# Moving the second batch's statistics, power, normalisation and three transpositions to earlier slots of a software pipeline

### What does this kernel compute?

```python
def layernorm(x, w, b):
    mu = jnp.mean(x, axis=-1, keepdims=True)
    var = jnp.var(x, axis=-1, keepdims=True)
    return (x - mu) * jax.lax.rsqrt(var + EPS) * w + b
...
b, n, _ = latents.shape          # 32, 64, 128
s = context.shape[1]             # 1601
lat = layernorm(latents, ln_l_w, ln_l_b)
ctx = layernorm(context, ln_c_w, ln_c_b)
q = (lat @ Wq).reshape(b, n, H, D).transpose(0, 2, 1, 3)    # 16 heads of 64
kv = ctx @ Wkv
...
attn = jnp.einsum('bhnd,bhsd->bhns', q, k) * scale
attn = jnp.clip(attn, -11.0, 11.0)
attn = jax.nn.softmax(attn, axis=-1)
out = jnp.einsum('bhns,bhsd->bhnd', attn, v)
out = out.transpose(0, 2, 1, 3).reshape(b, n, INNER)
return out @ Wo + bo
...
x = x + _L0_xattn_ref(_layernorm(x, axis=-1), ctx_1024, ...)
x = x + _L0_attn_ref(_layernorm(x, axis=-1), ...)
x = x + _L0_ffn_ref(_layernorm(x, axis=-1), ...)
```

### What does the change do?

The steady iterations get new tables of slots; the first iteration has tables of its own. The second batch's statistics move from slots 12 to 14, 18 and 19 to slots 9 to 11, 13 and 14, their aggregation from slot 20 to 14. GpSimd's power is split from the normalisation and stands in slot 14; the normalisation moves from slots 20, 21, 23 and 24 to 17, 18, 20 and 21. The first batch's four rounds of transpositions move from slots 14 to 17 to slots 11, 14, 16 and 16, and the product `qp1` of slot 11 goes to `bank_a`, since `bank_b` holds the first round there. In the first iteration `qp1` goes to slot 12 and the second batch's normalisation to slots 19, 20, 22 and 23, with its power in 18. No computation is added or left out.

```diff
--- before.py
+++ after.py
@@ -54,37 +54,45 @@
 
 
 XT1_SLOTS = (3, 4, 5, 6)
-XT0_SLOTS = (14, 15, 16, 17)
+XT0_SLOTS = (11, 14, 16, 16)
 XT0_BANK_A = (2,)
 Z_SLOT = 7
 QP_SLOTS = (9, 11, 22, 23)
-QP_BANK_A = (3,)
+QP_BANK_A = (1, 3)
 
 A_FRONT = [(10, "y"), (12, "h1t"), (13, "q0"), (14, "k"), (15, "v"), (20, "s0")]
 B_FRONT = [(13, "q1"), (20, "s1")]
 A_BACK = [(0, "pt0"), (2, "pv0"), (4, "wo"), (7, "xht"), (8, "ul")]
 B_BACK = [(1, "pt1"), (2, "pv1"), (10, "hot"), (12, "w2")]
 B_TILES = [(slot, f"xt1_{r}") for r, slot in enumerate(XT1_SLOTS)]
-A_PREP = ([(slot, f"xt0_{r}") for r, slot in enumerate(XT0_SLOTS) if r in XT0_BANK_A]
-          + [(slot, f"qp{r}") for r, slot in enumerate(QP_SLOTS) if r in QP_BANK_A])
-B_PREP = ([(Z_SLOT, "zt")] + [(slot, f"xt0_{r}") for r, slot in enumerate(XT0_SLOTS) if r not in XT0_BANK_A]
-          + [(slot, f"qp{r}") for r, slot in enumerate(QP_SLOTS) if r not in QP_BANK_A])
+
+def prep_uses(xt0_slots, qp_slots):
+    a = ([(slot, f"xt0_{r}") for r, slot in enumerate(xt0_slots) if r in XT0_BANK_A]
+         + [(slot, f"qp{r}") for r, slot in enumerate(qp_slots) if r in QP_BANK_A])
+    b = ([(Z_SLOT, "zt")] + [(slot, f"xt0_{r}") for r, slot in enumerate(xt0_slots) if r not in XT0_BANK_A]
+         + [(slot, f"qp{r}") for r, slot in enumerate(qp_slots) if r not in QP_BANK_A])
+    return a, b
+
+
 
 STATS0 = {0: (0, 3), 1: (3, 4), 4: (4, 8), 6: (8, 10), 7: (10, 13)}
-STATS1 = {12: (0, 2), 13: (2, 5), 14: (5, 8), 18: (8, 10), 19: (10, 13)}
-AGGR0, AGGR1 = 8, 20
+STATS1 = {9: (0, 3), 10: (3, 5), 11: (5, 7), 13: (7, 10), 14: (10, 13)}
+AGGR0, AGGR1 = 8, 14
 
 SIDE_FIRST = (1, 16)
-NORM0, NORM1 = (9, 10, 12, 13), (20, 21, 23, 24)
+NORM0, NORM1 = (9, 10, 12, 13), (17, 18, 20, 21)
 
 
 A_FIRST = ([(3, "wv0"), (5, "n0"), (6, "n2"), (7, "b1")] + [(slot, f"xt1_{r}") for r, slot in enumerate((8, 9, 10, 11))])
 B_FIRST = [(3, "wv1"), (5, "n1"), (6, "n3")]
 FIRST_XT1_SLOTS = (8, 9, 10, 11)
+FIRST_XT0_SLOTS = (14, 15, 16, 17)
+FIRST_QP_SLOTS = (9, 12, 22, 23)
 FIRST_STATS0 = {6: (0, 4), 7: (4, 8), 8: (8, 13)}
 FIRST_STATS1 = {14: (0, 3), 15: (3, 6), 16: (6, 9), 17: (9, 13)}
 FIRST_AGGR0, FIRST_AGGR1 = 9, 18
 FIRST_NORM0 = (10, 11, 12, 13)
+FIRST_NORM1 = (19, 20, 22, 23)
 
 
 def columns(table):
@@ -109,7 +117,11 @@
         self.stats1 = FIRST_STATS1 if self.first else STATS1
         self.aggr0 = FIRST_AGGR0 if self.first else AGGR0
         self.aggr1 = FIRST_AGGR1 if self.first else AGGR1
+        self.xt0_slots = FIRST_XT0_SLOTS if self.first else XT0_SLOTS
+        self.qp_slots = FIRST_QP_SLOTS if self.first else QP_SLOTS
+        A_PREP, B_PREP = prep_uses(self.xt0_slots, self.qp_slots)
         self.norm0 = FIRST_NORM0 if self.first else NORM0
+        self.norm1 = FIRST_NORM1 if self.first else NORM1
         self.order_a, self.base_a = self.uses(A_FIRST, [(back, A_BACK, 2, PAIRS), (front, A_FRONT, 1, PAIRS), (prep, A_PREP, 0, PAIRS - 1)])
         self.order_b, self.base_b = self.uses(B_FIRST, [(back, B_BACK, 2, PAIRS), (front, B_FRONT, 1, PAIRS),
                                                         (tiles and not self.first, B_TILES, 1, PAIRS - 1), (prep, B_PREP, 0, PAIRS - 1)])
@@ -215,6 +227,9 @@
         def tiles_of(r):
             return range(4 * r, min(4 * r + 4, TILES))
 
+        def rounds_at(it, i):
+            return [k for k, slot in enumerate(it.xt0_slots) if slot == i]
+
         def since(count, start):
 
             return not isinstance(count, int) or count > start
@@ -294,13 +309,17 @@
         def normalise(pool, B, b, part, first=0):
 
             if part == first:
-                at = 4 * first
-                pool.wait_ge(stats_ready, B + 1)
-                nc.gpsimd.tensor_tensor(rstd[:, at:TILES], var_eps[:, at:TILES], neg_half[:, at:TILES], ALU.pow).then_inc(rstd_ready, 1)
-                nc.gpsimd.memset(ctx[b][:, at:TILES, 0:1], 1.0)
+                if b == 0 or isinstance(B, int) and B == 1:
+                    deviations(pool, B, b, first)
                 pool.wait_ge(rstd_ready, B + 1)
                 settle(pool)
             normalise_tiles(b, part)
+
+        def deviations(pool, B, b, first=0):
+            at = 4 * first
+            pool.wait_ge(stats_ready, B + 1)
+            nc.gpsimd.tensor_tensor(rstd[:, at:TILES], var_eps[:, at:TILES], neg_half[:, at:TILES], ALU.pow).then_inc(rstd_ready, 1)
+            nc.gpsimd.memset(ctx[b][:, at:TILES, 0:1], 1.0)
 
         xh_hi = [sb(f"xh_hi{i}", [128, TILES, DIM], f32r) for i in range(2)]
         xh_lo = [sb(f"xh_lo{i}", [128, TILES, DIM], f32r) for i in range(2)]
@@ -678,12 +697,14 @@
                             pool.wait_ge(rope_pool_step, 2 * r + 2)
                             pool.wait_ge(rope_dve_step, 2 * r + 1)
                             nc.gpsimd.tensor_tensor(odd, rope[2], rope[3], ALU.add).then_inc(rope_odd_ready, 1)
+                        if it.prep and i == (18 if it.first else 14):
+                            deviations(pool, 2 * n + 1, 1)
                         if it.prep and i in it.norm0:
                             normalise(pool, 2 * n, 0, it.norm0.index(i))
                         if it.tiles and p < LAST and i == 20:
                             divide_out(2 * p, 0)
-                        if it.prep and i in NORM1:
-                            normalise(pool, 2 * n + 1, 1, NORM1.index(i))
+                        if it.prep and i in it.norm1:
+                            normalise(pool, 2 * n + 1, 1, it.norm1.index(i))
 
                 def start():
                     for b in range(2):
@@ -845,8 +866,8 @@
                         nc.scalar.copy(logits[:, :], bank_a[:, 2 * PT:2 * PT + EXPERTS]).then_inc(logits_ready, 1)
                         nc.scalar.activation(hidden[:, 0, :], bank_a[:, 0:PT], ACT.Gelu, bias=b1c[:, 0:1])
                         nc.scalar.activation(hidden[:, 1, :], bank_a[:, PT:2 * PT], ACT.Gelu, bias=b1c[:, 1:2]).then_inc(a_drained, 1)
-                    if it.prep and i - 1 in QP_SLOTS:
-                        k = QP_SLOTS.index(i - 1)
+                    if it.prep and i - 1 in it.qp_slots:
+                        k = it.qp_slots.index(i - 1)
                         ps, filled, _, count = bank(it, f"qp{k}")
                         act.wait_ge(filled, count)
                         nc.scalar.copy(by_head(q_hi[1 - it.parity], k),
@@ -872,9 +893,9 @@
                             last = nc.scalar.copy(v_diag[on, :, :, on],
                                                   bank_a[on, :].rearrange("p (b k two d) -> p b k two d", b=2, k=2, two=2)[:, :, :, half, :])
                         last.then_inc(a_drained, 1)
-                    if it.prep and i - 1 in XT0_SLOTS:
-                        k = XT0_SLOTS.index(i - 1)
-                        high_t(it, f"xt0_{k}", 2 * n, 0, k)
+                    for k in rounds_at(it, i - 1):
+                        if it.prep:
+                            high_t(it, f"xt0_{k}", 2 * n, 0, k)
                     if it.front and i == 19:
                         act.wait_ge(rope_even_ready, r + 1)
                         act.wait_ge(rope_odd_ready, r + 1)
@@ -1012,11 +1033,11 @@
                     if it.tiles and i - 1 in it.xt1_slots:
                         k = it.xt1_slots.index(i - 1)
                         low_t(it, f"xt1_{k}", 2 * p + 1, 1, k)
-                    if it.prep and i - 1 in XT0_SLOTS:
-                        k = XT0_SLOTS.index(i - 1)
-                        low_t(it, f"xt0_{k}", 2 * n, 0, k)
-                    if it.prep and i - 1 in QP_SLOTS:
-                        k = QP_SLOTS.index(i - 1)
+                    for k in rounds_at(it, i - 1):
+                        if it.prep:
+                            low_t(it, f"xt0_{k}", 2 * n, 0, k)
+                    if it.prep and i - 1 in it.qp_slots:
+                        k = it.qp_slots.index(i - 1)
                         ps, _, drained, _ = bank(it, f"qp{k}")
                         dve.wait_ge(q_hi_ready, n * 4 + k + 1)
                         nc.vector.tensor_tensor(by_head(q_lo[1 - it.parity], k),
@@ -1547,11 +1568,11 @@
                             use_b(it, "zt")
                             pe.wait_ge(z_ready, n + 1)
                             nc.tensor.transpose(bank_b[:, 0:PT], zf[:, :], ident).then_inc(b_filled, 1)
-                        if it.prep and i in XT0_SLOTS:
-                            k = XT0_SLOTS.index(i)
-                            transpose_context(it, f"xt0_{k}", 2 * n, 0, k)
-                        if it.prep and i in QP_SLOTS:
-                            k = QP_SLOTS.index(i)
+                        for k in rounds_at(it, i):
+                            if it.prep:
+                                transpose_context(it, f"xt0_{k}", 2 * n, 0, k)
+                        if it.prep and i in it.qp_slots:
+                            k = it.qp_slots.index(i)
                             ps, filled, drained, count = bank(it, f"qp{k}")
```

### Where does the old version spend its time?

One profiled execution on the slowest core, in us unless ns is written; L12 is line 12 of the kernel. 1 busy time (PEld: TensorE's weight loads), 2 busy tenths in 40 slices (PEclk: granted clock), 3 DMA queues, 4 the chain that ended last, 5 costly groups with the idle time before them and its releaser, 6 DMA issues.

```text
span 1583.7 us, 23572 instructions
## 1 busy us (share of the span) xinstructions
PE 1541.9 (97%) x8246; PEld 1266.4 (80%) x8246; DVE 1365.8 (86%) x2617; ACT 1144.7 (72%) x1483; POOL 743.9 (47%) x708
## 2 busy tenths in 40 slices
PE   7999999999999999999999999999999999999996
PEld 6878788787878878888787887878788788887875
DVE  6888998979889798897989989798897988979785
ACT  5676787777777777777767777777777777777663
POOL 4554533555444555434556335654345554444212
PEclk9999999999999999999999999999999999999998
DMA  3111110011110011110111100111100111100000
GB/s 129 59 38 35 38 35 17 24 36 39 35 40 20 18 38 35 40 35 2 39 37 38 35 23 18 37 39 35 40 14 24 38 35 40 35 3 16 17 1 4
DMA packets 21111, 50.79 MB, mean 32 GB/s; under 512 B 4185, under 2 KB 12674, under 8 KB 20610
## 3 DMA queue, kind: packets, MB, share of 16 engines
q1 hardware_dynamic: 20994, 49.29, 9.2%
HBM read 47.98 MB, written 1.17 MB: 31 GB/s over the span
## 4 chain that ended last, share of the span: by engine, by line
PE 66%; DVE 26%; issue 3%; ACT 3%; DMA 0%; POOL 0%; ACTq 0%; POOLq 0%; DVEq 0%
PE out_ps L1369 25%; PE score_ps L1369 24%; DVE p_lo L971 10%; DVE expo L1238 4%; PE bank_a L1592 3%; DVE xh_lo L996 2%; PE bank_b L1445 2%; PE bank_b L1559 2%; PE bank_a L1642 2%; DVE xt_lo L990 1%; PE bank_a L1568 1%; DVE att L1199 1%; DVE att L1191 1%; DVE att_max L1197 1%; DVE mean_var L263 1%
## 5 line engine op out<-in xcount | busy, mean ns | idle before, releaser
L895 ACT ACTIVATE expo<-score_ps 128x1024 f32<-128x1024 f32 (+1 forms) x416 | 427.7, 1028 | 242.0 <-PE score_ps L1369 238.2
L971 DVE TENSOR_TENSOR p_lo<-expo,p_hi 128x1024 fp32r<-128x1024 f32 (+1 forms) x416 | 540.9, 1300 | 12.7 <-ACT p_hi L783 12.3
L783 ACT CAST p_hi<-expo 128x1024 fp32r<-128x1024 f32 (+1 forms) x416 | 434.5, 1045 | 64.9 <-DVE expo L1238 47.4
L1238 DVE TENSOR_SCALAR expo<-expo 128x1024 f32<-128x1024 f32 (+1 forms) x416 | 334.3, 804 | 89.2 <-ACT expo L895 89.1
L290 POOL TENSOR_SCALAR ctx<-ctx,neg_mean,rstd 128x127 f32<-128x127 f32 (+1 forms) x416 | 357.3, 873 | 3.7
L1369 PE MATMUL score_ps<-q_hi,xt_hi 128*128 128x512 f32 x830 | 285.8, 425 | 0.0
L1369 PE MATMUL out_ps<-p_hi,xh_hi 128*128 128x512 f32 (+1 forms) x832 | 268.0, 403 | 17.0 <-DVE p_lo L971 14.1
L1369 PE MATMUL score_ps<-q_lo,xt_hi 128*128 128x512 f32 x830 | 259.1, 393 | 0.0
L1369 PE MATMUL out_ps<-p_lo,xh_hi 128*128 128x512 f32 (+1 forms) x832 | 258.2, 391 | 0.0
L1369 PE MATMUL out_ps<-p_hi,xh_lo 128*128 128x512 f32 (+1 forms) x832 | 257.6, 391 | 0.0
L1369 PE MATMUL score_ps<-q_hi,xt_lo 128*128 128x512 f32 x830 | 257.6, 391 | 0.0
(11 more groups left out here) (314 smaller groups left out, 1919.4 us busy)
## 6 DMA issues: line engine op xcount, KB each, us to landing
ctx<-in_ctx SPq DMA_DIRECT2D x32, 768.0 KB
shared<-recip_row SPq DMA_DIRECT2D x30, 512.0 KB, 3.6
kept_sb<-in_kept SPq DMA_DIRECT2D x1, 1412.0 KB, 5.6
shared<-in_project SPq DMA_DIRECT2D x1, 1090.0 KB, 4.9
ctx<-in_ctx SPq DMA_DIRECT2D x32, 32.5 KB
xq<-in_x SPq DMA_DIRECT2D x16, 64.0 KB, 4.0
kept_sb<-in_values SPq DMA_DIRECT2D x1, 1024.0 KB, 8.8
res<-in_x SPq DMA_DIRECT2D x16, 64.0 KB, 3.7
```

Source lines behind the costliest of these rows:

```text
L783: nc.scalar.copy(p_hi[i % P_BUFFERS][0:m, :], e_buffer(parity, i)[0:m, :]).then_inc(p_hi_ready, 1)
L895: nc.scalar.activation(e_buffer(it.parity, i)[0:m, :], score_ps[i % 2][0:m, :], ACT.Exp).then_inc(exp_ready, 1)
L971: nc.vector.tensor_tensor(p_lo[k][0:m, :], e_buffer(parity, i)[0:m, :], p_hi[k][0:m, :].bitcast(f32), ALU.subtract).then_inc(p_lo_ready, 1)
L1238: nc.vector.tensor_scalar(e, e, float(np.exp(-CLIP)), float(np.exp(CLIP)), ALU.max, ALU.min).then_inc(clipped, 1)
```

### How fast was the old version?

| | |
|---|---|
| Time, median of 3 runs | 1587.26 us (1586.8 to 1587.63) |
| Profiled execution, own time | 1585.48 us |
| Its span | 1583.7 us |
| Mean granted TensorE clock | 0.996 |
| TensorE (PE) busy | 1541.9 us, 97% |
| VectorE (DVE) busy | 1365.8 us, 86% |
| ScalarE (ACT) busy | 1144.7 us, 72% |
| GpSimd (POOL) busy | 743.9 us, 47% |
| Chain that ended last, by engine | PE 66%; DVE 26%; ACT 3%; issue 3% |

### What was expected?

The prediction took TensorE, busy for 97% of the span, to bound the kernel. Waits of 14.1 us less some 4 that stay gave 1587.3 - 10 = 1577.3 us; it predicted 1577.5 us, range 1571.5 to 1585.5 us.

### Faster or slower?

The kernel now needs 0.74% less time.

The changed kernel took 1575.06 us (median; 1574.72 to 1575.56 in 4 runs) against 1587.03 us for the kernel before beside it (1585.93 to 1587.63). The ratio is 0.9926, 95% interval 0.9908 to 0.9943: 12.0 us faster. The profiled span fell from 1583.7 to 1573.3 us, with a granted TensorE clock of 0.996 in both. Of these 10.4 us, 7.4 came out of TensorE's busy time (1541.9 us before, 1534.5 after) and 3.0 out of its idle time, although its instructions are the same.

The account below looks back on a forecast made before the run.

Parts of the forecast that it names:

- VectorE bounds slots 16 to 22: Slots 16 to 22: the chain runs through VectorE without a pause, ending in a short TensorE wait for p_lo, 0.9 us an iteration.
- the work finds room in slots 9 to 14: Slots 9 to 14: VectorE waits for ScalarE there; its 1.80 us idle before slot 14's clip is room for the aggregation.
- the ceiling of the gain: Whole span: all TensorE waits for p_lo, 14.1 us in 31 times, are the most the change can gain.
- GpSimd's collisions with VectorE move but are not added: GpSimd's power and normalisation come earlier; their collisions with VectorE only change place, with no cost counted.
- its strongest way to a slower kernel: Slot 12's two drains and slot 14's power: TensorE waits 0.3 us more in 15 iterations, about 1592 us; slower 0.08.
- the transpositions take 0.69 us out of VectorE's stretch: Slots 16 to 22: a transposition's residue of 0.69 us leaves VectorE's stretch, part of 2.36 us removed an iteration.
- A small wait from the doubled drain of slot 12: Slots 12 and 17: doubled drains hand both banks back in one slot, giving new small waits within the 4 us.
- The sum: Whole kernel: 14.1 us of waits less some 4 us that stay gives 10 us less, 1587.3 - 10 = 1577.3 us.
- The term of 4 us that was to stay: Waits expected to remain: the head, the first iteration and new small waits from doubled drains, some 4 us together.

### Why was the prediction right in its number, and where two of its steps missed?

**The main cause.** The kernel is faster because VectorE's statistics and aggregation for the second batch left slots 18 to 20, where VectorE worked without a pause and TensorE, up to slot 24, was held up behind its low parts of the exponentials (`p_lo`), for slots 9 to 14, where VectorE had idle time. With this part alone the kernel took 1567.4 us against 1586.3 us, 18.9 us faster. In its trace the stretch from slot 21 to 24 falls from 13.90 to 12.88 us and the one after it from 20.09 to 19.78 us; 1.33 us in 14 iterations are 18.6 us. The whole change brought 12.0 us, because its other parts came to a loss in sum: GpSimd's power (the variance raised to -1/2) in slot 14 takes back what the transpositions give and more.

**That VectorE bounds slots 16 to 22 and that its work there is worth moving** was right. The chain of waits ran through VectorE from 742.2 to 770.2 us of the profiled span; after the change its share of the chain is 8% and not 26%, and the waits for `p_lo` fell from 14.1 to 1.3 us.

**That the work finds room in slots 9 to 14** was right for VectorE. With the statistics alone, slots 4 to 15 took 44.72 us, exactly as before, and the clip of slot 14 still had idle time before it (0.44 us).

**That TensorE's recorded waits for `p_lo`, 14.1 us, are the ceiling of the gain** was wrong. With statistics and transpositions moved and GpSimd's work left where it was, the kernel took 1562.7 us, 23.5 us faster. TensorE's instructions are the same, yet its busy time fell from 1541.9 to 1531.0 us, 10.9 us, and its idle time (span less busy) from 41.8 to 30.1 us, 11.7 us. Nearly half of the lost time stood inside records that count as busy: of the 10.9 us, 6.7 us were in one group, the first matmuls behind `p_lo` (`out_ps<-p_hi,xh_hi`, 268.0 us before and 261.3 us then). The trace of the kernel before has a row that hints at it, the same wait on the side of the weight loads (total us, times, longest):

```profile
PEld out_ps L1369 <- DVE p_lo L971: 41.8, 74, 1.0
```

It fell to 3.0 us in 4 times. Not all of such a wait is lost, since weight loads and matmuls overlap: in the kernel before they are busy for 80% and 97% of the same span. The Trainium skill, "Perfetto Trace Analysis", section "Identifying the Most-Contended Engine", calls matmul busy time a poor measure of the distance to the roofline and takes MFU (the matmul work done against the peak) and the busy share of weight loads instead. This case's rows agree: in that kernel matmuls are 98% busy as in the changed one, which is 12.3 us slower, and their busy time shrank with the span, while the weight loads' busy time stayed within 0.4% of before (1266.4 and 1271.1 us).

**That GpSimd's collisions with VectorE move but are not added** was wrong, and this is the larger miss: it cost the change half of what it could have had. The power of slot 14 takes 2.44 us and ends at 735.27 us, and only then the two products of GpSimd's rotation for the self attention start. `p_lo` of slot 15 follows the first product by 0.33 us and takes 2.31 us; with the power in slot 17 it follows by 1.16 us and takes 1.48 us. The 0.83 us go straight to TensorE, which waits for the copy of the accumulator behind it: slots 16 to 20 take 17.58 us, and 16.73 us without GpSimd's earlier part. With the power alone left in slot 14 and the normalisation late the kernel took 1574.5 us, 11.8 us more than with both late. VectorE's busy time for the same instructions says the same: 1350.5 us with both late, 1369.9 us in the changed kernel. The prediction named this very delay as its strongest way to a slower kernel, at 0.3 us an iteration more than what is saved, and gave slower 0.08; the delay happens in each of the 14 iterations, at 0.85 us, and the statistics outweigh it.

**How one product can cost so much.** The rows read as one engine standing still while the other works. In the changed kernel GpSimd's first product runs from 735.29 to 736.86 us; VectorE's `p_lo`, whose record starts at 735.62, ends 1.07 us after it, about its usual length. The second product, from 736.82 on, ends 1.45 us after `p_lo`, and the clip, from 737.86 on, ends 0.54 us after that product (usually 0.7 us long). The Trainium skill, "SBUF — State Buffer", section "Who interferes with whom", says that VectorE and GpSimd share one pair of ports, that a VectorE instruction with two SBUF inputs contends with a GpSimd instruction that reads SBUF, and that "issue order, not op shape, decides who blocks". This trace agrees: `p_lo`, with two inputs, and the two products end one after the other in the order in which they start, and the clip, with one input, is held up in the same way. The loss to `p_lo` is about what was left of the product ahead of it: 1.24 us were left and 1.09 were lost, and with the power in slot 17 0.41 were left and 0.26 lost.

**That the transpositions take 0.69 us out of VectorE's stretch** was right, but not that this shows in the whole change. With the transpositions alone the kernel took 1579.7 us, 6.6 us faster; beside the statistics they are worth 4.7 us. With power and normalisation early they are worth nothing that can be measured (1574.9 us without them, 1575.1 us with them), since slots 16 to 20 then wait for the accumulator's copy behind the late product, and the round of transpositions in slot 11 costs 0.24 us in slots 4 to 15. A small wait from the doubled drain of slot 12 was foreseen, and this is it: TensorE's weight load for the experts' product waits 6.6 us in 13 times for `xt_lo`.

**The sum** gave 1577.3 us, the forecast was 1577.5 us, and 1575.06 us was measured. The term of 4 us that was to stay is near what the rows show: 1.3 us of waits for `p_lo` stayed, and the wait of slot 12 costs 0.24 us in 14 iterations, 3.4 us. The rest came near by luck, because two misses offset each other: the ceiling was taken at 14.1 us where 23.5 us were to be had, and the power in slot 14, taken as free, cost about 12 us.

Two things stay open. Why the early normalisation costs 4.5 us with the power in slot 17 and nothing measurable with it in slot 14 was not isolated. The traces fit one reading: in the first case normalisation holds GpSimd until 756.13 us, so its product of `o_t` with the reciprocals of the sums falls on VectorE's subtraction and clip of slot 22 (1.95 and 1.78 us, against 1.22 and 0.88 with power and normalisation late); in the second TensorE comes 0.85 us later and VectorE has that much slack. Nor is it shown why the statistics with the transpositions give 23.5 us and the two apart 18.9 and 6.6 us. From slot 21 on the transpositions alone save 0.44 us and then lose 0.35 us, and beside the statistics they do neither. The kernel with the transpositions alone also has the power before GpSimd's product with the reciprocals, which so starts late, and no run separates this from the 0.35 us.

### What carries over to other kernels?

Move work off the engine that ends a stretch into slots where the same engine has idle time before its next instruction, and count the room by engine and slot. When an off-path engine's work moves with it, follow what stands behind it in that engine's program order, instruction by instruction, up to the next one that runs beside work of the bottleneck and slows it: here 2.44 us of GpSimd work that stood on no chain cost 12 us, because in each of 14 iterations it pushed a product 0.8 us further onto VectorE's path. Do not take an engine's recorded idle time for the most that a schedule can give back; compare its busy time for the same instructions too, and look at what its weight loads wait for.

### What did the hardware show that was not expected?

- How long the other engine's instruction still has to run sets the loss: the same `p_lo`, a tensor-tensor operation on 128x1024, took 1.22 us alone, 1.48 us when it started 1.16 us behind GpSimd's product of 128x640 (1.57 us long), and 2.31 us when it started 0.33 us behind it.
- GpSimd pays too. Its tensor-scalar operation on 128x127 takes 0.46 us at the least, and eight of them took 16.01 us in the changed kernel's slots 17 to 20, beside a VectorE that has only two short pauses in that time (744.41 to 760.42 us).
- Two delays did not add up: the early normalisation cost 4.5 us with the power in slot 17, and nothing that could be measured once the power in slot 14 had put TensorE behind.
